# Gate and up of an expert layer with the weights as the stationary side, in blocks of 128x128

## The diff under test

Gate and up now take a 128x128 block of the weights as the stationary side and the 128 rows as the moving side. The result comes with the feature on the partition and the row on the free axis, which is the layout that `down` needs, so `turn_hidden`, its PSUM bank and its semaphore `h_t` are gone; `hTh` and `hTl` are made from `hh` in SBUF. Gate has a semaphore of its own (`gate_ps`). The weights are addressed in a flat view, and the table holds the expert's offset in elements.

```diff
+        flat_h = wh[:, :, :].rearrange("p a n -> p (a n)")
+        flat_l = wl[:, :, :].rearrange("p a n -> p (a n)")
...
                 def gates(j, par):
-                    act.wait_ge(gu, n0 + j + 1)
+                    act.wait_ge(gate_ps, n0 + j + 1)
                     act.activation(sg[:, par, :], bank[G[par]][:, :], ACT.Silu).then_inc(sg_ready, 1)
 
                 def h_high(j, par):
-                    act.wait_ge(h_t, n0 + j + 1)
-                    act.activation(hTh[:, par, :, :].rearrange("p c t -> p (c t)"), bank[HT][:, :],
+                    act.wait_ge(h_ready, n0 + j + 1)
+                    if not isinstance(j, int) or layer or j >= 2:
+                        act.wait_ge(y_ps, n0 + j - 1)
+                    act.activation(hTh[:, par, :, :].rearrange("p c t -> p (c t)"), hh[:, par, :],
                                    ACT.Copy).then_inc(hTh_ready, 1)
...
-                step(dve.tensor_scalar(etab[:, NT:TILES], etab_f[:, :], 3.0, None, ALU.mult))
+                step(dve.tensor_scalar(etab[:, NT:TILES], etab_f[:, :], 3.0 * WCOL, None, ALU.mult))
...
                 def hidden(j, par):
+                    if not isinstance(j, int) or j >= 2 or layer > 0:
+                        dve.wait_ge(hTl_ready, n0 + j - 1)
                     dve.wait_ge(sg_ready, n0 + j + 1)
+                    dve.wait_ge(gu, n0 + j + 1)
...
                 def h_low(j, par):
                     dve.wait_ge(hTh_ready, n0 + j + 1)
-                    dve.tensor_tensor(hTl[:, par, :, :].rearrange("p c t -> p (c t)"), bank[HT][:, :],
+                    dve.tensor_tensor(hTl[:, par, :, :].rearrange("p c t -> p (c t)"), hh[:, par, :],
...
-                def weights(e, part, m, k, cols):
-                    buf = (wh, wl)[part]
+                def weights(e, part, m, at, n):
+                    flat = (flat_h, flat_l)[part]
                     if isinstance(e, int):
-                        return buf[:, e + m, k * cols:(k + 1) * cols]
-                    return buf[:, bass.ds(e + m, 1), k * cols:(k + 1) * cols]
+                        return flat[:, e + m * WCOL + at:e + m * WCOL + at + n]
+                    return flat[:, bass.ds(e + (m * WCOL + at), n)]
 
                 def gate_up(j, par, e, waits=True):
                     pe.wait_ge(xl_ready, n0 + j + 1)
                     if waits:
                         pe.wait_ge(h_ready, n0 + j - 1)
-                    outs = (bank[G[par]][:, :], bank[U[par]][:, :])
-                    for k in range(KC):
-                        for m in range(2):
-                            mm(outs[m], xh[:, par, k, :], weights(e, 0, m, k, FF), k == 0, False)
-                            mm(outs[m], xh[:, par, k, :], weights(e, 1, m, k, FF), False, False)
-                        for m in range(2):
-                            ins = mm(outs[m], xl[:, par, k, :], weights(e, 0, m, k, FF), False, k == KC - 1)
-                    ins.then_inc(gu, 1)
+                    for m, done in ((0, gate_ps), (1, gu)):
+                        out = bank[(G, U)[m][par]]
+                        for f in range(FC):
+                            cols = out[:, f * P:(f + 1) * P]
+                            for k in range(KC):
+                                hi = weights(e, 0, m, k * FF + f * P, P)
+                                mm(cols, hi, xh[:, par, k, :], f == 0 and k == 0, False)
+                                mm(cols, hi, xl[:, par, k, :], False, False)
+                                ins = mm(cols, weights(e, 1, m, k * FF + f * P, P), xh[:, par, k, :], False,
+                                         f == FC - 1 and k == KC - 1)
+                        ins.then_inc(done, 1)
...
-                def turn_hidden(j, par):
-                    pe.wait_ge(h_ready, n0 + j + 1)
-                    for c in range(FC):
-                        ins = pe.transpose(bank[HT][:, c * P:(c + 1) * P], hh[:, par, c * P:(c + 1) * P], ident)
-                    ins.then_inc(h_t, 1)
...
-                    return pe.snap(pe.value_load(etab[0:1, bass.ds(j, 1)], min_val=0, max_val=3 * E))
+                    return pe.snap(pe.value_load(etab[0:1, bass.ds(j, 1)], min_val=0, max_val=3 * E * WCOL))
...
                         gate_up(j, par, 0 if shared else expert(j))
                         down(j - 2, par, 0 if shared_down else expert(j - 2), shared_down)
-                        turn_hidden(j - 1, 1 - par)
```

More of the change, by code:

```diff
@@ L1599, in experts_and_attention_b @@
              "xn_out scattered").split()]
-        (xs_t, xh_ready, xl_ready, gu, sg_ready, h_ready, h_t, hTh_ready, hTl_ready, y_ps, y_ready,
+        (xs_t, xh_ready, xl_ready, gate_ps, gu, sg_ready, h_ready, hTh_ready, hTl_ready, y_ps, y_ready,
          combined) = [sem(n) for n in (
-             "xs_t xh_ready xl_ready gu sg_ready h_ready h_t hTh_ready hTl_ready by_ps by_ready "
+             "xs_t xh_ready xl_ready gate_ps gu sg_ready h_ready hTh_ready hTl_ready by_ps by_ready "
              "combined").split()]
@@ L1613, in experts_and_attention_b @@
         ident = const(cst, "ident")
-        X, G, U, HT, Y, RT = 0, (1, 2), (3, 4), 7, 6, 5
+        X, G, U, Y, RT = 0, (1, 2), (3, 4), 6, 5
         qkv = stage[:, :, :].rearrange("p a b -> p (a b)").rearrange("p (c s n) -> p c s n", c=2, s=SEQ)
@@ L2319, in down @@
                     for c in range(FC):
-                        mm(bank[Y][:, 0:D], hTh[:, par, c, :], weights(e, 0, 2, c, D), c == 0, False)
-                        mm(bank[Y][:, 0:D], hTh[:, par, c, :], weights(e, 1, 2, c, D), False, False)
-                        ins = mm(bank[Y][:, 0:D], hTl[:, par, c, :], weights(e, 0, 2, c, D), False, c == FC - 1)
+                        mm(bank[Y][:, 0:D], hTh[:, par, c, :], weights(e, 0, 2, c * D, D), c == 0, False)
+                        mm(bank[Y][:, 0:D], hTh[:, par, c, :], weights(e, 1, 2, c * D, D), False, False)
+                        ins = mm(bank[Y][:, 0:D], hTl[:, par, c, :], weights(e, 0, 2, c * D, D), False, c == FC - 1)
                     ins.then_inc(y_ps, 1)
-                def turn_hidden(j, par):
-                    pe.wait_ge(h_ready, n0 + j + 1)
-                    for c in range(FC):
-                        ins = pe.transpose(bank[HT][:, c * P:(c + 1) * P], hh[:, par, c * P:(c + 1) * P], ident)
-                    ins.then_inc(h_t, 1)
                 def expert(j):
-                    return pe.snap(pe.value_load(etab[0:1, bass.ds(j, 1)], min_val=0, max_val=3 * E))
+                    return pe.snap(pe.value_load(etab[0:1, bass.ds(j, 1)], min_val=0, max_val=3 * E * WCOL))
                 rows_in(0, 0, waits=False)
@@ L2341, in moe @@
                 rank()
-                turn_hidden(0, 0)
                 def pair_of_tiles(i, shared, shared_down=False):
@@ L2364, in moe @@
                 down(j - 2, 0, expert(j - 2))
-                turn_hidden(j - 1, 1)
                 down(j - 1, 1, expert(j - 1))
-                turn_hidden(j, 0)
                 down(j, 0, expert(j))
```

## The program it belongs to

```python
shared_out = _gated_mlp(x, sh_gate, sh_up, sh_down)
probs = softmax(x @ wg.T)
top_w, top_idx = top_k(probs, 2)
top_w = top_w / sum(top_w)
comb = sum(one_hot(top_idx, 8) * top_w[..., None], axis=1)
for e in range(8):                       # FF = 512, HID = 256
    h = silu(x @ ex_gate[e].T) * (x @ ex_up[e].T)
    out = out + h @ ex_down[e].T * comb[:, e:e + 1]
return out + shared_out
```

## The kernel as it stood

| what | before |
|---|---|
| median of 3 runs | 1240.33 us |
| the profiled execution: its own time, its span | 1243.78 us, 1242.0 us |
| TensorE matmuls (PE) busy | 1019.3 us, 82%, x7580 |
| TensorE weight loads (PEld) busy | 669.5 us, 54%, x7637 |
| VectorE busy | 639.6 us, 52% |
| ScalarE busy | 429.0 us, 35% |
| GpSimd busy | 356.8 us, 29% |
| granted TensorE clock, whole span | 0.841 |
| granted clock and PE busy, 1080 to 1120 us (expert layer 2) | 1.00, 39.74 of 40 us |
| granted clock and PE busy, 540 to 580 us (start of expert layer 1) | 0.83, 24.33 of 40 us |

### One profiled run, no edit

How to read it: one execution, slowest core, us unless ns; L and a number is a source line. 1 busy time by engine, 2 the same in 40 slices (tenths; PEclk the granted TensorE clock), 3 DMA queues, 4 the chain that set the end, 5 groups by cost and what they waited for, 6 DMA issues and landing times.

```text
span 1242.0 us, 22551 instructions
## 1 busy us (share of the span) xinstructions
PE 1019.3 (82%) x7580; PEld 669.5 (54%) x7637; DVE 639.6 (52%) x1452; ACT 429.0 (35%) x918; POOL 356.8 (29%) x397
## 2 busy tenths in 40 slices
PE   5568877888898988776799999946758999999990
PEld 3345554555555454643466666625546656666660
DVE  4466554556455353695753333358784543333335
ACT  3434345444352431231233333322323323333330
POOL 5456443213020100127612222212120451222220
PEclk9678869679677585597899999977877999999995
DMA  6366321101000000735611121131001231121116
GB/s 226 72 190 202 114 77 39 44 22 31 6 6 22 1 1 1 243 101 182 217 49 56 56 59 60 47 115 35 17 19 58 86 102 44 60 59 55 55 42 211
DMA packets 66265, 95.67 MB, mean 77 GB/s; under 512 B 8536, under 2 KB 50648, under 8 KB 66072
## 3 DMA queue, kind: packets, MB, share of 16 engines
q1 hardware_dynamic: 44120, 62.20, 16.2%
q0 software_dynamic: 6816, 18.65, 4.2%
q10 hardware_dynamic: 15264, 13.94, 4.2%
HBM read 47.24 MB, written 36.77 MB: 68 GB/s over the span
## 4 chain that ended last, share of the span: by engine, by line
PE 28%; issue 13%; DVE 8%; POOL 4%; DMA 3%; ACT 2%; SPq 1%; DVEq 0%; POOLq 0%
PE bank L2232 24%; POOL slots_y L1757 3%; PE bank L2328 2%; DMA stage<-in_we 1%; PE bank L2289 1%; DMA gat<-slots_y 1%; DVE work L1632 1%; DVE x L2128 1%; DVE wl L2051 1%; POOL slots_x L1744 1%; PE bank L2242 1%; DVE xnb L1967 1%; POOL place_i L1751 1%; DVE wh L2045 1%; DVE st L1945 1%
## 5 line engine op out<-in xcount | busy, mean ns | idle before, releaser
L2074 DVE TENSOR_TENSOR work<-bank,work 128x512 f32<-128x512 f32 x110 | 75.8, 689 | 257.1 <-ACT work L1833 256.9
L2232 PE MATMUL bank<-wl,xh 128*128 (+1 forms) x438 | 169.5, 387 | 3.9 <-issue 1.2
L1757 POOL DMA_INDIRECT slots_y<-work,place_i x78 | 76.7, 983 | 269.9 <-ACT work L1846 265.1
L2232 PE MATMUL bank<-wh,xh 128*128 (+1 forms) x386 | 149.4, 387 | 0.1
L2232 PE MATMUL bank<-wh,xl 128*128 (+1 forms) x440 | 133.4, 385 | 0.0
L2232 PE MATMUL bank<-wh,hTh 128*128 (+1 forms) x440 | 120.9, 275 | 9.3 <-DVE hTl L2078 9.3
L2232 PE MATMUL bank<-wh,hTl 128*128 (+1 forms) x440 | 120.9, 275 | 0.0
L2232 PE MATMUL bank<-wl,hTh 128*128 (+1 forms) x440 | 120.8, 275 | 0.0
L1846 ACT ACTIVATE work<-bank 128x256 f32<-128x256 f32 x78 | 30.0, 385 | 222.5 <-PE bank L2232 211.2
L1833 ACT ACTIVATE work<-bank 128x512 f32<-128x512 f32 x110 | 65.3, 593 | 78.8 <-PE bank L2232 75.0
L1744 POOL DMA_INDIRECT slots_x<-xnb,slot_i x64 | 66.9, 1046 | 78.6 <-DVE slot_i L2038 60.4
(11 more groups left out here) (251 smaller groups left out, 2033.4 us busy)
## 6 DMA issues: line engine op xcount, KB each, us to landing
stage<-in_we SPq DMA_DIRECT2D x27, 512.0 KB, 4.9
slots_x<-arena SPq DMA_DIRECT2D x13, 771.0 KB, 5.1
xs<-slots_x ACTq DMA_DIRECT2D x78, 128.5 KB, 2.1
gat<-slots_y SPq DMA_DIRECT2D x32, 256.0 KB, 3.0
arena<-wraw SPq DMA_DIRECT2D x32, 128.0 KB, 2.1
rows_s<-xnb SPq DMA_DIRECT2D x32, 128.0 KB, 2.6
xs<-rows_s ACTq DMA_DIRECT2D x28, 128.0 KB, 2.3
qs<-arena SPq DMA_DIRECT2D x48, 64.0 KB, 2.0
```

The costliest lines, as they stand in the source:

```text
L1757: pool.indirect_dma_start(slots_y, bass.IndirectOffsetOnAxis(ap=place_i[:, j:j + 1], axis=0), ysb[:, j % 2, :], None).then_inc(y_out[j % 2 ...
L2074: dve.tensor_tensor(hh[:, par, :], bank[U[par]][:, :], sg[:, par, :], ALU.mult).then_inc(h_ready, 1)
L2232: return pe.matmul(out, lhs, rhs, start=start, stop=stop, skip_group_check=True)
```

## Expected

The prediction took TensorE to bound the expert layers' tiles, with its queue running dry in routed tiles after the change. Shared tiles gave -9 us and routed tiles +8 us, nearly cancelling: 1243 us, range 1205 to 1305.

## On the chip

New time over old: 1.145, so slower.

The kernel became slower: 1421.7 us (median of four runs, 1419.01 to 1422.64) against 1242.69 us of the kernel before, a ratio of 1.145 with a 95% interval of 1.141 to 1.150. The forecast was 1243 us with a range of 1205 to 1305.

A forecast was written before the change was run, and what follows sets the result against it.

The forecast's parts named there:

- The array's own time: Gate and up on TensorE: 48 matmuls of 128 columns at 56 ns, 2.69 us; a fixed-weight tile gains about 0.33 us.
- The gain of about 9 us in the shared tiles: Tiles with fixed weights: some 26 of 32 bound by TensorE, each about 0.33 us shorter, -9 us.
- The step that failed: Routed gate and up: 16 block addresses per weight half, 1.25 us beside 96 instructions; tile 4.65 against 4.55 us, +8 us.
- The gap in front of down: Routed tiles: TensorE's queue runs dry, most of the read ahead of down becomes visible, about 0.4 to 0.5 us.
- The way to the other side: Routed tiles: load and matmul cost the queue 45 ns, tile 5.4 us, kernel 1300 us; slower by over 2%, chance 0.40.

## Afterwards

### Why the kernel became slower, and where the prediction went wrong

The main cause: in the 78 routed tiles the weights are addressed by the expert's number in a register, and cutting gate and up into 128x128 blocks raised the computed addresses of these two products from 8 to 32 a tile. TensorE's own queue computes them in line with the loads and matmuls. Before, that work was hidden behind matmuls of 216 ns; behind matmuls of 56 ns it is not. In the tile that was looked at, gate and up took 3.86 us instead of 2.59 and the whole tile 6.90 instead of 4.55 (7.0 on average), and the routed stretches of the two layers grew by 180.7 us, all of the 178 us by which the kernel's span grew. With fixed addresses in gate and up, and all else kept, the kernel took 1263.0 us in one run instead of 1421.7; with no register addresses and no reads of the table at all 1229.2, 2% under the kernel before on the same chip (ratio 0.980, 0.975 to 0.986).

Three other explanations fell. The 48 short matmuls alone are not the cost: with fixed addresses everywhere a routed tile took 4.21 us. When the rows were made the stationary side again, with the same 48 short matmuls and the same addresses, the kernel took 1423.7 us: the side that is addressed does not matter. When all 48 matmuls took one register-addressed block, it took 1263.3: a register address as such costs the stream nothing, computing many of them does.

The price of an address could be read before the change. Of the kernel before, the register operations in TensorE's queue that compute the addresses of down for one tile (duration ns min/median/max, first and last start us):

```profile
L2232 PEldq FUSED_REGOPS  x4: 46/46/60, 1198.3 to 1199.0; - x4
L2232 PEldq ALU_OP  x4: 32/32/32, 1198.4 to 1199.1; - x4
```

These eight start between 1198.27 and 1199.12 us, 121 ns apart on average, though their records are 32 to 60 ns long. Over both kernels' routed tiles the median distances from an address operation to the next are the same, 124 or 125 ns and 113 ns, so two addresses take the queue about 237 ns, the loads and matmuls between them included. An estimate from these distances: after the change, 40 addresses a tile (32 for gate and up, 8 for down) at 118 ns are 4.7 us, and the two reads of the table, with the register operations around them, 0.84 us each; that is 6.4 of the 7.0 us of a tile, more than the 4.21 of TensorE's matmuls. Before it, 16 addresses and the two reads were 3.6 of 4.55 us: the queue had less than 1 us a tile to spare, and the change gave it 2.8 us more to do.

Point by point:

- *The array's own time was right.* The prediction took 56 ns for a load and a matmul of 128 columns, and 4.55 - 0.33 = 4.22 us for a tile with constant addresses. Shared tiles after the change take 4.22 us with starts 56 ns apart. The Trainium skill, page "TensorE: Matmul & The Clock Gate", section "Back-to-back issue gap", has a formula for a single matmul, columns over 2.4 plus 2.5 ns, that gives 55.8 ns, and this trace agrees. The same section gives about 81 ns a matmul for a stream of load and matmul pairs at 128 columns; the shared tiles, a stream of just such pairs at 56 ns, do not show that, and the measurement decides. The routed tiles come near it with 236 / 3 = 79 ns (82 on average), but their reason is another, since with constant addresses they too ran at 56.
- *The gain of about 9 us in the shared tiles did not come.* The step counted 26 of the 32 shared tiles as bound by TensorE, and the tiles did get 0.33 us shorter. But the end of the shared stretch in layer 2 is set by GpSimd's scatter of the rows, for which ScalarE waits before it fetches the first routed tile. TensorE stood there for 2.4 us before and for 8.2 after. From the layer's first converted rows to the first read of routed rows it took 68.9 us before (949.5 to 1018.4) and 69.7 after (1034.4 to 1104.1); in layer 1, 95.4 and 95.2.
- *The step that failed is the price of an address.* The prediction saw the mechanism, named TensorE's queue as the limit and counted 16 addresses in each half. It then priced them by the length of their records, 16 x 78 ns = 1.25 us, and set them beside the issue of 96 instructions, so that a routed tile would come to 4.65 us. But the stream of gate and up took 3.86 us, where 2.69 was forecast: its 16 groups of three matmuls mostly start 236 ns apart, every fourth one later (246 ns on average). When nothing is computed, three loads and three matmuls are issued in 114 ns or less (the run with half the columns in two of three); with the two operations the group takes 236. So they hold a group up by at least 122 ns and not 78: after each, the trace shows a pause of 30 to 50 ns until the load that uses the address starts, and the queue's own pace is the 237 ns for two addresses that stand above. (Its total of 1243 us follows, with 9 us off and 8 on, from the 1243.78 us of the profiled execution; from the median of 1240.33 it would be 1239, which changes nothing here.)
- *The gap in front of down was forecast at 0.4 to 0.5 us and was 0.90, and one of 0.50 us in front of gate was not forecast.* The first follows from the addresses of gate and up. A queue that has computed them has no matmuls in reserve when the read of the table comes, and the read is dearer than its record: with the register operations before and behind it (151 ns the longest), pauses of 58 to 61 ns between them, and the first address of down, it takes 0.94 us, from 1344.89 to the load at 1345.82. With fixed addresses in gate and up and both reads kept, 17 matmuls were still to start when the queue turned to the read, and the gap in front of down shrank to 0.13 us (0.19 from start to start, less the 0.06 of the last matmul). The gap in front of gate has another source, for there it only went from 0.59 to 0.49 us on average, and a routed tile took 4.9 us, where it took 4.21 with no reads and no register addresses. Those 0.7 us a tile are the price of the two reads and of down's addresses together, which no run parts; in the kernel before they were hidden. The forecast left the second read out of its sum without giving a reason.
- *The way to the other side was right in kind and too small.* It put the slow case at 5.4 us a tile and 1300 us, by assuming 45 ns of issue per matmul. Issue is cheaper than that (under 38 ns a pair); the pauses behind the register operations, and the gaps, bring 6.90 us. The range ended at 1305.

Not settled: what the pause behind a register operation is. It is no cost of going over to an array instruction alone, since 58 to 61 ns also lie between two register operations with nothing between them in the trace (1345.502 to 1345.560 and 1345.668 to 1345.729), whatever the length of the first (18, 32, 151 and 300 ns in that stretch); whether it is a wait for the register's new value or a fixed cost of each such operation, no run here parts. Open, too, is why every fourth group of gate and up starts 30 ns late or more, which is once in 32 instructions of the queue (a group has three loads, three matmuls and two address operations). Nor was it tried whether the gain of the turned layout can be had with computed addresses, for instance with fewer of them a tile.

### What to carry to other kernels

Before a product with register-addressed operands is cut into smaller pieces, count the distinct addresses per tile on the issuing queue and compare them with the array time that is left to hide them: here the queue took about 118 ns for each, and 16 of them a tile were hidden where the array needed 4.55 us, but 40 were not where it needed 4.21. The record of a register operation is not its price; look in the trace that you have for the distance from its start to the start of the next one. And a stage that ends on a wait for another engine gives nothing back when its tiles get shorter.

### What the runs showed of the hardware

- A load of a 128x128 bf16 block and a matmul of 128 columns follow each other every 56 ns for 48 pairs in a row, at a granted clock of 1.00, with constant addresses and with one register address. With 64 columns in two of three, three pairs take 114 ns.
- An address operation in TensorE's queue (46 or 32 ns by its record) is followed by a pause of about 50 or 30 ns before the load that needs it, and the next address operation starts 124 or 113 ns after it, in both kernels. Two of them turn a group of 114 to 167 ns into one of 236 ns.
- With no addresses to compute in gate and up, TensorE's queue turned to the read ahead of down with 17 matmuls of gate and up still to start in nearly every tile, with full and with half columns alike.
- A read of a value from SBUF by TensorE's queue takes 0.30 us as a rule (0.47 in the tile shown with fixed addresses in gate and up). It opened a gap of 0.90 us in front of down where the queue was busy with addresses, 0.13 us where it was not, and 0.47 us (0.50 from start to start) behind a stream of 1.92 us without them: the faster the matmuls in front are used up, the less of a read they hide.
